# One gate product of the feed-forward stage moved on VectorE, and a later start for GpSimd's sine product

**Profiler page.** The page is one execution under the profiler, slowest core; times in us unless marked ns, Lnnn a source line. Parts: engine busy times, 40 slices in busy tenths (PEclk is TensorE's granted clock), DMA queues, the critical chain, the costliest instruction groups (busy, mean ns, idle before and its releaser), DMA issues.

```text
span 1107.8 us, 22718 instructions
## 1 busy us (share of the span) xinstructions
PE 928.5 (84%) x7813; PEld 632.2 (57%) x7813; DVE 750.0 (68%) x1593; ACT 584.7 (53%) x1337; POOL 616.2 (56%) x363
## 2 busy tenths in 40 slices
PE   2885799999999879979999999997888565763887
PEld 2673377777777654435777777775543254552443
DVE  3685677777777645556777777775466399996442
ACT  2826477777777642236777777775322222121443
POOL 1110676667766645867666666664657078875210
PEclk9995799999999999989999999999899878886999
DMA  8001111111111102212112111211111000000011
GB/s 241 1 1 28 59 42 39 37 44 39 36 36 44 24 19 99 80 31 69 37 38 47 37 36 36 48 34 30 39 57 67 10 9 20 9 1 0 10 29 38
DMA packets 40469, 44.41 MB, mean 40 GB/s; under 512 B 12179, under 2 KB 27486, under 8 KB 40030
## 3 DMA queue, kind: packets, MB, share of 16 engines
q1 hardware_dynamic: 38140, 43.46, 14.4%
q10 hardware_dynamic: 2274, 0.26, 0.2%
HBM read 18.27 MB, written 2.10 MB: 18 GB/s over the span
## 4 chain that ended last, share of the span: by engine, by line
PE 64%; DVE 17%; issue 7%; POOL 5%; ACT 4%; DMA 1%; DVEq 1%; ACTq 1%; POOLq 0%; SPq 0%
PE PS L711 6%; PE PS L716 6%; PE PS L741 6%; PE PS L762 6%; PE PS L776 5%; PE PS L712 5%; PE PS L749 5%; PE PS L725 5%; PE PS L770 3%; PE PS L973 3%; PE PS L1362 3%; PE PS L1370 2%; PE PS L974 2%; POOL arena L1335 2%; DVE PS L1302 2%
## 5 line engine op out<-in xcount | busy, mean ns | idle before, releaser
L896 POOL TENSOR_TENSOR arena<-arena,ropes 128x1024 f32<-128x1024 f32 x64 | 214.2, 3347 | 202.7 <-DVE arena L866 196.1
L903 POOL TENSOR_TENSOR arena<-arena 128x1024 f32<-128x1024 f32 x64 | 151.2, 2362 | 7.3 <-issue 2.4
L823 ACT ACTIVATE arena<-PS,mxs 128x128 f32<-128x128 f32 x512 | 138.6, 391 | 0.3 <-DVE mxs L886 0.3
L848 DVE TENSOR_REDUCE floor<-arena 128x16 f32<-128x1024 f32 x64 | 78.1, 1220 | 87.7 <-ACT arena L804 87.7
L948 POOL TENSOR_TENSOR rsg<-mvg,mhalf 128x4 f32<-128x4 f32 x32 | 32.4, 1012 | 144.9 <-DVE mvg L944 144.1
L804 ACT ACTIVATE arena<-PS 128x1024 f32<-128x1024 f32 x64 | 65.7, 1026 | 82.9 <-PE PS L712 82.9
L1013 ACT ACTIVATE arena<-PS,b1c 128x512 f32<-128x512 f32 (+1 forms) x48 | 32.9, 686 | 110.7 <-PE PS L974 110.7
L886 DVE TENSOR_REDUCE mxs<-PS 128x8 f32<-128x1024 f32 x64 | 78.3, 1224 | 17.8 <-PE PS L741 14.0
L875 DVE TENSOR_TENSOR arena<-arena,ropes 128x1024 f32<-128x1024 f32 x64 | 82.6, 1290 | 11.4 <-DVE arena L866 10.7
L711 PE MATMUL PS<-wqkv,arena 128*128 128x512 f32 x128 | 74.8, 667 | 17.0 <-DVE arena L866 13.2
L776 PEld LDWEIGHTS PS<-arena,wo 128*128 128x128 f32 x512 | 68.6, 196 | 32.7 <-issue 29.0
(11 more groups left out here) (210 smaller groups left out, 1928.2 us busy)
## 6 DMA issues: line engine op xcount, KB each, us to landing
arena<-arena SPq DMA_DIRECT2D x128, 130.0 KB, 2.3
arena<-in_L_ffn_up_weights SPq DMA_DIRECT2D x9, 512.0 KB, 3.8
arena<-in_L_ffn_down_weights SPq DMA_DIRECT2D x9, 512.0 KB, 3.8
arena<-XA SPq DMA_DIRECT2D x128, 32.0 KB, 1.9
arena<-in_L_attn_x SPq DMA_DIRECT2D x2, 1024.0 KB, 6.6
arena<-XB SPq DMA_DIRECT2D x8, 256.0 KB, 2.2
out_x<-arena SPq DMA_DIRECT2D x8, 256.0 KB, 2.3
wqkv<-in_L_ffn_wqkv SPq DMA_DIRECT2D x2, 768.0 KB, 4.6
```

The source lines that it names most:

```text
L823: x = act.activation(EX[:, par % 2, k, :], PS[:, 4 + k // PAIRS, (k % PAIRS) * P:(k % PAIRS + 1) * P], ACT.Exp, bias=mxs[:, k:k + 1])
L896: pool.tensor_tensor(QS, QN[:, par % 2], tab, ALU.mult).then_inc(s.qk_s, 1)
L903: pool.tensor_tensor(QR.rearrange(halves, x=2), QC.rearrange(halves, x=2), QS.rearrange(halves, x=2)[:, :, ::-1, :], ALU.add).then_inc(s.q ...
```

**Starting point.**

| what | value |
|---|---|
| time, median of 3 (lowest, highest) | 1109.59 us (1108.94, 1112.37) |
| the profiled execution: its time, its span | 1109.63 us, 1107.8 us |
| busy: PE, DVE, POOL, ACT | 928.5, 750.0, 616.2, 584.7 us |
| mean granted TensorE clock | 0.936 of full |
| an attention tile, steady: starts of two cosine products | 249.18, 257.70: 8.52 us apart |
| a group, first feed-forward layer: starts of two third product pairs | 455.05, 464.00: 8.95 us apart |
| a group, second feed-forward layer: starts of two first gate products | 822.21, 832.64: 10.43 us apart |

**Reference program.**

```python
q = l2norm(q) * qs;  k = l2norm(k) * ksc
q = q * cos * scale + rotate_half(q) * sin * scale      # 8 heads of 64
k = k * cos / scale + rotate_half(k) * sin / scale
...
x = x + o @ wo
h = shift_token(x)
h = (h - mu) / jnp.sqrt(var + 1e-05) * lg + lb
a, g = jnp.split(h @ w1 + b1, 2, axis=-1)               # 341 columns each
x = x + (a * jax.nn.gelu(g, approximate=False)) @ w2 + b2
```

**Change tried.** The first gate product of group m-1 moves on VectorE from behind the residual to between the statistics and the centring of group m. Its result gets a second buffer, used by odd groups, so its wait for the down product is for the group before the last one. In attention GpSimd's sine product waits for VectorE's cosine product instead of the scaled q and k, and the addition that follows drops that wait.

```diff
@@ -612,6 +612,13 @@
         HSG, HNG, HFG = cut(2, BANK), cut(4, P), cut(2, BANK)
         GE, HD = cut(2, BANK), cut(len(HT), BANK)
         bwr, cmp = area(cut.at, 2, 4 * HIDDEN // 2), area(cut.at + 4 * HIDDEN, 2, HIDDEN)
+        HDB = area(cut.at + 6 * HIDDEN, BANK)
+        assert cut.at + 6 * HIDDEN + BANK <= ARENA
+
+        def hidden_tile(j, par):
+
+            return HDB if j == 0 and par else HD[:, j, :]
+
         stg, mvg, rsg, nbg = sb("stg", 4, 6), sb("mvg", 4, 2), sb("rsg", 4), sb("nbg", 4)
 
         def batch(t, bits):
@@ -890,14 +897,13 @@
 
         def pool_attention(pool, L):
             def sines(t, par):
-                within(pool, s.qk_n, L, t + 1)
+                within(pool, s.qk_c, L, t + 1)
                 within(pool, s.qk_rot, L, t)
                 tab = ropes[:, cols(t & 7, 1), 2:4, :].rearrange("p t j d -> p (t j) d").unsqueeze(2).to_broadcast([P, 2, HEADS, DH])
                 pool.tensor_tensor(QS, QN[:, par % 2], tab, ALU.mult).then_inc(s.qk_s, 1)
 
             def rotated(t, par):
                 within(pool, s.qk_s, L, t + 1)
-                within(pool, s.qk_c, L, t + 1)
                 within(pool, s.tr, L, t)
                 halves = "p j h (x d) -> p (j h) x d"
                 pool.tensor_tensor(QR.rearrange(halves, x=2), QC.rearrange(halves, x=2),
@@ -980,7 +986,7 @@
                 within(pe, s.m_hid, base * NH, m * NH + NH)
                 within(pe, s.m_res, base, m)
                 for j, (row, k) in enumerate(HT):
-                    x = pe.matmul(PS[:, 7, :], w2[0:k, j, :], HD[0:k, j, :], start=(j == 0), stop=(j == NH - 1))
+                    x = pe.matmul(PS[:, 7, :], w2[0:k, j, :], hidden_tile(j, par)[0:k, :], start=(j == 0), stop=(j == NH - 1))
                 x.then_inc(s.m_o, 1)
 
             def turn(m, par):
@@ -1039,8 +1045,8 @@
                     k = HT[j][1]
                     x = (NH * par + j) % 2
                     within(dve, s.m_g, base * NH, m * NH + j + 1)
-                    within(dve, s.m_o, base, m)
-                    dve.scalar_tensor_tensor(HD[0:k, j, :], PS[0:k, UP[x], :], b1c[0:k, 0, j:j + 1], GE[0:k, x, :], ALU.add, ALU.mult).then_inc(s.m_hid, 1)
+                    within(dve, s.m_o, base, m - (j == 0))
+                    dve.scalar_tensor_tensor(hidden_tile(j, par)[0:k, :], PS[0:k, UP[x], :], b1c[0:k, 0, j:j + 1], GE[0:k, x, :], ALU.add, ALU.mult).then_inc(s.m_hid, 1)
                 return f
 
             def residual(m, par):
@@ -1067,8 +1073,8 @@
                     dve.tensor_tensor(bcol[:, 0:4], bcol[:, 0:4], bcols[:, 0:4], ALU.add).then_inc(s.wd, 1)
                     dve.tensor_tensor(bcol[:, 4:5], bcols[:, 4:5], bcols[:, 5:6], ALU.add).then_inc(s.bcol, 1)
 
-            return Pipeline(dve, GROUPS, ((0, lambda m, p: dve_stats(dve, base, m, p)), (0, lambda m, p: dve_center(dve, base, m, p)), (2, residual),
-                                          (2, coupled if base else nothing), (1, hidden(0)), (1, hidden(1)), (1, hidden(2)), (0, prepare)), 3, 2, 2)
+            return Pipeline(dve, GROUPS, ((0, lambda m, p: dve_stats(dve, base, m, p)), (1, hidden(0)), (0, lambda m, p: dve_center(dve, base, m, p)), (2, residual),
+                                          (2, coupled if base else nothing), (1, hidden(1)), (1, hidden(2)), (0, prepare)), 3, 2, 2)
 
         def pool_compose(pool, n):
```

**Effect.** New time over old: 0.9928, so faster.

The changed kernel takes 1105.01 us (median of 20 runs) where the kernel before, timed beside it, takes 1110.57 us (20 runs). The ratio is 0.9928, with a 95% interval of 0.9908 to 0.9948: it is faster by 0.7%. The medians lie 5.6 us apart; the means of the runs that the ratio compares, 1103.05 and 1111.01 us, lie 8.0 us apart. Both kernels scatter with the mean TensorE clock that an execution is granted: 7 runs of the changed kernel took 1094.84 to 1100.84 us at 0.937 to 0.943 and 9 took 1104.97 to 1111.78 us at 0.924 to 0.928, while the kernel before, timed 23 times beside the experiments, took 1108.06 to 1111.05 us at 0.937 to 0.939 and 1113.43 to 1114.73 us (4 runs) at 0.926 to 0.928. The profiled execution has a clock of 0.938, takes 1099.15 us and spans 1097.4 us: it is one of the shorter ones, 10.4 us shorter than the span before.

What follows compares the result with a forecast made beforehand. TensorE was to bound steady attention and the first feed-forward layer, the gate product to delay the second's groups. Sum: 1109.6 - 8.9 - 0.5 + 2.6 + 0.5 = 1103.3 us; predicted 1103, 8 in 10 between 1097 and 1110.

Steps and rivals of the forecast that it cites:

- Second layer, forecast 8.9 us: Second feed-forward layer: third pair stands behind the transposes alone, group falls from 10.43 towards 8.95 us, 8.9 us over six groups.
- First layer, forecast 0.5 us: First feed-forward layer: TensorE bounds it at one group every 8.95 us, so only 0.5 us is gained.
- The second buffer: Feed-forward: said to let the first gate product go ahead of the down products; no size of its own.
- Given back where attention drains into the feed-forward: Start of each feed-forward layer: second group's centring behind first group's gate product, transposes near 787.2 instead of 785.88, 1.3 us each.
- Attention, forecast 0.5 us slower: Attention: sine product shrinks from 3.44 to 2.36 us, starts 1.23 us later, rotated tile 0.2 us later; 0.5 us for the ends.
- the slack: Attention: 0.31 us between the rotated tile being ready (255.08) and TensorE's load (255.39), said to just take the 0.2 us delay.
- The way to slower: Attention: sine product keeps 3.44 us, 0.9 us beyond the slack reaches TensorE in some 50 tiles, 45 us, 1148 us; slower 0.10.

**Why the prediction was right.**

The time lies in the range, the direction is right, and the gain forecast (7 us) is near the one measured (5.6 us between the medians, 8.0 us by the ratio). Main cause: VectorE's first gate product stood between the centring and TensorE's third product pair of a group; moved into VectorE's wait for the reciprocal root, with a second buffer, it no longer holds that pair. With this part alone the kernel took 1101.51 us against 1111.26 (ratio 0.9913), and in the steady part of the two feed-forward layers it saves 9.65 and 2.14 us, to 0.03 us what the whole change saves there. With the attention part alone nothing measurable changed (1110.04 us, ratio 0.9991).

That the totals lie so near is luck in part. The span of the profiled execution fell by 10.4 us, against 6.3 us as the forecast's terms add up: both feed-forward layers gave more than was forecast, and attention gave 1.5 us where it was to cost 0.5. Against that, 9 of the changed kernel's 20 runs had a mean clock of 0.928 or less and took 1104.97 us or more; of the kernel before 4 of 23 had such a clock. Whether the change brings that about was not tested.

**Second layer, forecast 8.9 us: six groups that fall from 10.43 towards 8.95 us.** Right in mechanism, and near in size: the group falls from 10.43 to 8.61 us, and the steady stretch by 9.65 us, from 58.79 to 49.14.

**First layer, forecast 0.5 us because TensorE bounds it.** Mis-sized: it measured 2.17 us. A group of 8.95 us was not TensorE's floor: with nothing to wait for it takes 8.61 us. TensorE's products followed each other closely here, and still VectorE released them at one place in each group. Timeline of the first layer, before and then after:

```profile
463.21 0.74 DVE L1043 SCALAR_TENSOR_TENSOR arena<-PS,b1c,arena 128x512 f32<-128x512 f32 x1
463.28 0.60 PE L929 MATMUL PS<-ident,arena 128*128 128x128 f32 x4
...
464.00 1.09 PE L973 MATMUL PS<-arena,w 128*85 128x512 f32 x2
```

```profile
458.27 0.60 PE L935 MATMUL PS<-ident,arena 128*128 128x128 f32 x4
458.70 1.02 PE L979 MATMUL PS<-arena,w 128*85 128x512 f32 x2
```

Before, the third pair started 0.72 us after the transposes had, 0.05 us behind the end of the gate product; after, with nothing to hold it, 0.43 us after them. That is 0.29 of the 0.34 us by which the group shrank. One more group, where GpSimd's weight composition delays the root, keeps most of its length: third pairs 11.26 us apart before, 10.70 us after.

**The second buffer, said to be what lets the product go ahead of the down products.** Right for the first layer and for about half of the second: with the new order but one buffer VectorE sits 1.65 us for the down product, the first layer's steady stretch is back at 52.98 us (53.06 before), and the second's keeps about half of its gain (53.99 us; 58.79 before, 49.14 with the buffer). That kernel took 1106.15 us, ratio 0.9980 (0.9953 to 1.0008).

**Given back where attention drains into the feed-forward, forecast 1.3 us a layer, since the second group's centring now stands behind the first group's gate product.** The mechanism was right. Timeline of the changed kernel, second layer:

```profile
781.33 0.75 DVE L1049 SCALAR_TENSOR_TENSOR arena<-PS,b1c,arena 128x512 f32<-128x512 f32 x1 [2.48 <-ACT arena L1019]
782.00 1.36 DVE L960 TENSOR_SCALAR arena<-PS,mvg,rsg 128x128 f32<-128x128 f32 x4
...
783.41 0.66 PE L935 MATMUL PS<-ident,arena 128*128 128x128 f32 x4 [1.20 <-DVE arena L960]
```

The transposes start 4.90 us after the layer's first product, 783.41 - 778.51, where it was 3.70 us: 1.2 us later, and TensorE idles for them. What the forecast left out is the clock. Windows of the same drain a few us later, before and then after (busy time of PE, PEld, DVE, ACT and POOL, then the granted clock, DMA share and GB/s):

```profile
790.00:796.00 6.00, 4.88 (x16) 3.34 (x17) 2.09 (x11) 0.60 (x1) 0.00 (x0) 0.72 0.26 90
```

```profile
788.00:796.00 8.00, 7.13 (x18) 4.28 (x19) 1.77 (x11) 1.23 (x2) 1.69 (x3) 0.57 0.07 22
```

Behind a wait of 1.96 us for VectorE, which both kernels have (it ended at 790.43 and at 788.18), TensorE was granted 0.72 of full speed over 6 us before and 0.57 over 8 us after. The lead-in, from the layer's first product pair to the first pair of its third group, grew by 2.1 us in this layer. In the first layer it shrank by 0.2 us in the changed kernel's trace, where the clock stayed at 1.00, and grew by 2.7 us with the feed-forward part alone, whose clock was 0.52 and 0.63 in two windows there. So the loss at a drain was 1.2 us and what the clock made of it.

**Attention, forecast 0.5 us slower, because the sine product shrinks but starts later and the slack takes the rest.** The net is right within what could be measured; the two halves were not seen. Timeline of the changed kernel, a steady tile of the first layer:

```profile
250.13 1.22 DVE L882 TENSOR_TENSOR arena<-arena,ropes 128x1024 f32<-128x1024 f32 x1 [0.23 <-DVE arena L873]
...
251.61 2.37 POOL L903 TENSOR_TENSOR arena<-arena,ropes 128x1024 f32<-128x1024 f32 x1 [3.76 <-DVE arena L882]
...
254.06 2.35 POOL L909 TENSOR_TENSOR arena<-arena 128x1024 f32<-128x1024 f32 x1
...
255.88 0.57 DVE L863 TENSOR_TENSOR nrm<-nrm 128x16 f32<-128x16 f32 x1
...
256.47 1.09 PE L732 MATMUL PS<-ident,arena 128*128 128x128 f32 x8
```

The sine product shrinks as forecast, from 3.44 us to 2.37, but it starts 0.26 us after the cosine product's end, which I had left out. The addition ends 6.28 us after the cosine product's start, where it was 5.90: 0.38 us later, not 0.2. That is more than the 0.31 us that lay between the addition's end and TensorE's load of its result, and the tile goes from 8.52 to about 8.57 us. In the second layer the sine product starts 0.31 us or more after the cosine product's end in its steady tiles, and 22 of them take 191.49 us instead of 187.19, about 0.2 us more each. Against it stands the gain at the drain of the first layer: before, the cosine product of the last tile was held to 3.29 us by a sine product that had started first, and TensorE waited 2.13 us. The stretch from the first q product to the first feed-forward product is 3.2 us or more shorter in each of the three kernels traced that have the new wait.

**The way to slower, a sine product that keeps its 3.44 us and delays some 50 tiles.** It did not happen: all 64 sine products lie between 2.34 and 2.39 us.

**What to carry to other kernels.**

An engine with no long wait in steady state may still be released by another one at one point of its cycle: compare the same place held and free (0.72 and 0.43 us from the transposes' start to the third pair's here) before taking the cycle for its floor. When a product is moved into a wait, look at the drain and the fill too: there the new order put the centring behind the gate product and cost 1.2 us of TensorE. And when two engines are released by one signal, read the longest instance of each group beside the median: behind two cosine products of 64 at 3.29 us stood a wait of TensorE that the median, 1.23 us, does not show.

**What the runs showed of the hardware.**

In these traces VectorE and GpSimd held each other up in operations on two tensors in SBUF, for nearly the whole of the other's instruction and in either order. With VectorE first by 0.02 us, GpSimd's product took 3.44 us instead of 2.37, and VectorE's own took 1.23. With GpSimd first by 0.14 us, VectorE's took 3.29 us instead of 1.23, and GpSimd's 2.36. A small one was held as well: in the tile above VectorE's product of 128 x 16 values started at 255.88, beside GpSimd's addition, and ended at 256.45, 0.04 us after it, 0.57 us where the kernel before has a median of 0.18. All 64 of these took 31.6 us, against 12.2 before, while the cosine products fell from 82.6 to 78.4 us: that is 15.2 of the 16.2 us by which VectorE became busier. The Trainium skill, in "SBUF — State Buffer", section "Who interferes with whom", says that a VectorE instruction with two SBUF inputs contends with a GpSimd instruction that reads SBUF, and that issue order decides which of them blocks. The traces agree, with the numbers above.

The delay from the end of VectorE's cosine product to the start of the sine product that waits for it was 0.24 to 0.40 us in the 48 steady tiles of the changed kernel and 0.07 to 0.17 us in the 16 tiles at the start and the end of the layers. Why they differ was not tested.
